# Attention, projections and output stage on eight cores: every product of the attention steps issued as two 64-row halves

### Which function is being tuned?

```python
x = L0_attn_x                                    # (4, 4096, 1024)
qkv = einsum('bsi,oi->bso', x, W_qkv)            # 16 heads of 64
Q, K = apply_rope(Q), apply_rope(K)
scores = einsum('bhqd,bhkd->bhqk', Q, K) / sqrt(64)
attn = softmax(where(causal, scores, -inf))
out = einsum('bhqk,bhkd->bhqd', attn, V)         # back to (4, 4096, 1024)
x = layernorm(x + einsum('bsi,oi->bso', out, W_o))
x_dq = clip(round(x / scale), -127, 127) * scale
x = layernorm(x + einsum('bsi,oi->bso', x_dq, ternary_weight - 1) + bias)
```

### What was edited?

Every matmul of the 288 steps is now 64 rows deep. A filler piece of eight 128-row matmuls becomes eight lower and eight upper halves. Two pieces, each with its own PSUM bank, are taken together: in way 0 the lower half of the one is issued beside the upper half of the other, and once all eight of these pairs are done, way 1 issues the remaining halves. Value products work the same way with the two heads: a first pass takes lower keys of one head beside upper keys of the other, and a second pass, one step later and after the "turn" to the other way, takes the rest. The exponentials so live a step longer, and have six buffers instead of four; the four raw-K buffers move into a part of attn_n that is not in use yet. The order of filler around an iteration's first steps and the order of VectorE's work there are adapted, and the filler is spread over the steps by a new table. The first 80 pieces, the transposes and the tail keep full depth.

```diff
+SLOTS, JOB = [], []          # (way, piece, k); way 2: a transpose, full depth
+    else:
+        _new = [(way, _p, k) for way in range(2) for k in range(NITEM[PIECES[_p][0]])]
...
+        _w = [{0: 0.6, 1: 1.4}.get(s - STEP0[UN[2 * s][0]], 1.0) for s in range(_c0, _c1)]
...
-        exp_b = [sb(f"exp_b{i}", [128, 1024], BF16) for i in range(4)]
+        exp_b = [sb(f"exp_b{i}", [128, 1024], BF16) for i in range(6)]
...
-            kraw = [sbp(f"kraw{i}", [128, 1024], BF16) for i in range(4)]
+        def kraw(n, e):
+            c = (2 * (n % 4) + e) * 2048 + 1536
+            return attn_n[:, c:c + 512]
...
+            def half(p, k, h):
+                kind, i, q, e = PIECES[p]
+                bank, r = bank_of(p), slice(h * 64, (h + 1) * 64)
+                place = dict(tile_position=(h * 64, 0), skip_group_check=True)
+                new = (h == 0) == (p == pair_of(p))
+                if kind == "K":
+                    mm = te.matmul(bank, w_k[q][r, k * 256 + e * 128:k * 256 + (e + 1) * 128],
+                                   x_T[i % 2][r, k * 512:(k + 1) * 512],
+                                   start=(new and k == 0), stop=(not new and k == 7), **place)
...
+            def slot(m):
+                way, p, k = SLOTS[m]
+                if way == 2:
+                    item(ITEM0[p] + k)
+                    return
+                if k == 0 and way == 0:
+                    ready(p)
+                    ready(p + 1)
+                    pairs[0] += 1
+                if k == 0 and way == 1:
+                    te.wait_ge(s_pair, pairs[0])
+                low, high = (p, p + 1) if way == 0 else (p + 1, p)
...
+                    half(low, k, 0)
+                    mm = half(high, k, 1)
+                if k == NITEM[kind] - 1:
+                    mm.then_inc(s_pc, 2) if way else mm.then_inc(s_pair, 1)
...
+            def turn():
+                way[0] = 1 - way[0]
+                te.wait_ge(s_way, turns[0])
+
+            def av(t, second):
...
+                for u in (2 * t, 2 * t + 1):
...
+                    for b, (t_, c0, nc_, off) in enumerate(blocks):
+                        for k in range(2):
+                            hh = k ^ way[0]
+                            r = slice(k * 64, (k + 1) * 64)
+                            w0 = t_ * 192 + hh * 64
+                            mm = te.matmul(pAS[hh][:, c0:512], v_run[bi][r, w0:w0 + 128],
+                                           exp_b[u % 6][r, hh * 512 + off:hh * 512 + off + nc_],
+                                           start=(n == 0 and not second),
+                                           stop=(second and n == NU[sl] - 1 and b == len(blocks) - 1),
+                                           tile_position=(k * 64, 0), skip_group_check=True)
+                    if second:
+                        mm.then_inc(s_av, 1)
+                    elif u % 2:
+                        mm.then_inc(s_way, 1)
+                        turns[0] += 1
...
             for s in range(NSTEP):
                 scores(2 * s)
                 scores(2 * s + 1)
-                swap = s >= 2 and first_unit(s - 1)
...
-                if s:
-                    av(2 * s - 2)
-                    av(2 * s - 1)
-                if not swap:
-                    for m in range(M[s], M[s + 1]):
-                        item(m)
+                if s and r == 0:          # first step of an iteration
+                    turn()
+                    av(s - 2, True)
+                    av(s - 1, False)
+                    for m in fill:
+                        slot(m)
+                    turn()
+                    av(s - 1, True)
+                elif r == 1:
+                    for m in fill:
+                        slot(m)
+                    av(s - 1, False)
+                else:
+                    if s:
+                        turn()
+                        av(s - 2, True)
+                        av(s - 1, False)
+                    for m in fill:
+                        slot(m)
...
-                    if u >= 4:
-                        sc.wait_ge(s_av, u - 3)
+                    if u >= 6:
+                        sc.wait_ge(s_av, u - 5)
```

More of the change, by code:

```diff
@@ L80 @@
 UPFRONT = 80
-MARKS = [(0, ITEM0[UPFRONT]), (72, ITEM0[120]), (156, ITEM0[160]), (NSTEP, ITEM0[NOVER])]
-M = []
-for (_s0, _m0), (_s1, _m1) in zip(MARKS[:-1], MARKS[1:]):
[L84 to L87, removed]
+SLOTS, JOB = [], []
+_p = UPFRONT
+while _p < NOVER:
+    if PIECES[_p][0] == "T":
+        _new = [(2, _p, k) for k in range(NITEM["T"])]
+    else:
+        _new = [(way, _p, k) for way in range(2) for k in range(NITEM[PIECES[_p][0]])]
+    JOB += [(len(SLOTS), len(SLOTS) + len(_new))]
+    SLOTS += _new
+    _p += 1 if PIECES[_p][0] == "T" else 2
+AT = {p: k for k, (way, p, n) in reversed(list(enumerate(SLOTS)))}
+MARKS = [(0, 0), (72, AT[120]), (156, AT[160]), (NSTEP, len(SLOTS))]
+M = [0]
+for (_s0, _m0), (_s1, _m1) in zip(MARKS[:-1], MARKS[1:]):
+    _jobs = [(b, e) for b, e in JOB if _m0 <= b < _m1]
+    _size = [max(e - b, 4) for b, e in _jobs]
+    _cut = [_s0 + (_s1 - _s0) * sum(_size[:k]) // sum(_size) for k in range(len(_jobs) + 1)]
+    for (_b, _e), _c0, _c1 in zip(_jobs, _cut[:-1], _cut[1:]):
+        _w = [{0: 0.6, 1: 1.4}.get(s - STEP0[UN[2 * s][0]], 1.0) for s in range(_c0, _c1)]
+        M += [_b + int((_e - _b) * sum(_w[:k + 1]) / sum(_w) + 0.5) for k in range(len(_w))]
+DONE = [[p for k in range(M[s], M[s + 1]) for way, p0, n in SLOTS[k:k + 1]
+         if (way, n + 1) in ((1, NITEM[PIECES[p0][0]]), (2, 2)) for p in ((p0,) if way == 2 else (p0, p0 + 1))]
+        for s in range(NSTEP)]
+ROPES = [[] for s in range(NSTEP + 1)]
+TAKES = [[] for s in range(NSTEP + 1)]
+for _s in range(NSTEP):
+    TAKES[_s if _s in END else _s + 1] += DONE[_s]
+    _r = [p for p in DONE[_s] if PIECES[p][0] == "Q" or PIECES[p][0] == "K" and PIECES[p][3] == 1]
+    for _i, _p in enumerate(_r):
+        ROPES[_s + 1 + (_i > 0)].append(_p)
 ON_ACT = [p < 80 or (piece[0] == "T" and piece[1] >= 10) for p, piece in enumerate(PIECES)]
@@ L179, in build_nc @@
         s_xT, s_cs = sems("s_xT", 2), sems("s_cs", 2)
-        s_pc, s_evA, s_evD = sem("s_pc"), sem("s_evA"), sem("s_evD")
+        s_pc, s_pair, s_evA, s_evD = sem("s_pc"), sem("s_pair"), sem("s_evA"), sem("s_evD")
         s_rc, s_rs, s_re, s_krot = sem("s_rc"), sem("s_rs"), sem("s_re"), sem("s_krot")
@@ L183, in build_nc @@
         s_kr, s_vr = sems("s_kr", 2), sems("s_vr", 2)
-        s_sc, s_exp, s_mask, s_av = sem("s_sc"), sem("s_exp"), sem("s_mask"), sem("s_av")
+        s_sc, s_exp, s_mask, s_av, s_way = sem("s_sc"), sem("s_exp"), sem("s_mask"), sem("s_av"), sem("s_way")
         s_ones, s_cp, s_ln, s_rec, s_an = sem("s_ones"), sem("s_cp"), sem("s_ln"), sem("s_rec"), sem("s_an")
@@ L418, in item @@
                     mm.then_inc(s_pc, 1)
+            pairs = [0]
+            def half(p, k, h):
[7 more added lines that the diff above has]
+                                   start=(new and k == 0), stop=(not new and k == 7), **place)
+                elif kind == "V":
+                    mm = te.matmul(bank, x_T[i % 2][r, k * 512 + q * 128:k * 512 + (q + 1) * 128],
+                                   w_v[e][r, k * 512:(k + 1) * 512],
+                                   start=(new and k == 0), stop=(not new and k == 7), **place)
+                elif kind == "O":
+                    mm = te.matmul(bank, attn_n[r, k * 2048 + i * 128:k * 2048 + (i + 1) * 128],
+                                   w_oT[r, k * 1024 + q * 512:k * 1024 + (q + 1) * 512],
+                                   start=(new and k == 0), stop=(not new and k == 7), **place)
+                elif k == 0:
+                    mm = te.matmul(bank, onesb[r, :], biasb[r, q * 512:(q + 1) * 512],
+                                   start=new, stop=False, **place)
+                else:
+                    mm = te.matmul(bank, xqT[i % 2][r, (k - 1) * 128:k * 128],
+                                   w_fT[r, (k - 1) * 1024 + q * 512:(k - 1) * 1024 + (q + 1) * 512],
+                                   start=False, stop=(not new and k == 8), **place)
+                return mm
@@ new lines, in half_q @@
+            def half_q(p, k, h, ic):
+                kind, i, q, e = PIECES[p]
+                r, part = slice(h * 64, (h + 1) * 64), k // 4
+                new = (h == 0) == (p == pair_of(p))
+                own = x_T[i % 2][r, ic * 512:(ic + 1) * 512].rearrange("p (t c) -> p t c", t=4)[:, :, 0:64]
+                return te.matmul(bank_of(p)[:, part * 256:(part + 1) * 256].rearrange("p (t c) -> p t c", t=4),
+                                 w_q[q][r, ic * 256 + part * 128:ic * 256 + (part + 1) * 128], own,
+                                 start=(new and ic == 0), stop=(not new and ic == 7),
+                                 tile_position=(h * 64, 0), skip_group_check=True)
@@ new lines, in pair_of @@
+            def pair_of(p):
```

(102 more changed lines are left out.)

### Where does the old version spend its time?

The page is one execution under the profiler, slowest core; times in us unless marked ns, Lnnn a source line. Parts: engine busy times, 40 slices in busy tenths (PEclk is TensorE's granted clock), DMA queues, the critical chain, the costliest instruction groups (busy, mean ns, idle before and its releaser), DMA issues.

```text
span 906.1 us, 16652 instructions; the slowest of 8 cores (895.6 to 906.1 us)
## 1 busy us (share of the span) xinstructions
PE 838.6 (93%) x4772; PEld 365.2 (40%) x4772; DVE 442.9 (49%) x914; ACT 666.6 (74%) x926; POOL 20.5 (2%) x42
## 2 busy tenths in 40 slices
PE   3899999889999999999999999999999999999787
PEld 1355455433443343334543333333333333333333
DVE  2233532667555446442555433654543454444686
ACT  1333333678887888888888888889988889889575
POOL 4000000000000000000000000000000000000000
PEclk9999999989999999999999999999999999999988
DMA  8998854845573446434347618412342404411122
GB/s 129 153 184 195 200 145 142 188 108 159 162 175 88 140 146 124 169 105 155 125 72 249 150 67 285 169 68 103 145 146 71 169 1 169 169 48 47 45 73 93
DMA packets 49721, 120.71 MB, mean 133 GB/s; under 512 B 3939, under 2 KB 34787, under 8 KB 45028
## 3 DMA queue, kind: packets, MB, share of 16 engines
q1 hardware_dynamic: 44164, 98.58, 32.8%
q0 software_dynamic: 5472, 21.07, 14.9%
HBM read 107.16 MB, written 33.55 MB: 155 GB/s over the span
## 4 chain that ended last, share of the span: by engine, by line
PE 74%; DMA 9%; issue 6%; DVE 4%; ACT 4%; POOL 1%; DVEq 0%; ACTq 0%; SPq 0%; another core or an unknown queue 0%; POOLq 0%
PE pAS L453 24%; PE pSC L430 15%; PE pFl L390 11%; PE pFl L386 7%; PE pFl L398 6%; DMA w_v<-wvT 5%; PE pFl L411 4%; ACT exp_b L568 4%; PE pFl L402 4%; DMA v_run<-v_scr 1%; PE pSC L411 1%; DMA q_run<-q_scr 1%; DVE avs L726 1%; DMA q_scr<-krot 1%; PE pSC L402 1%
## 5 line engine op out<-in xcount | busy, mean ns | idle before, releaser
L568 ACT ACTIVATE exp_b<-pSC 128x1024 bf16<-128x1024 f32 (+2 forms) x576 | 516.3, 950 | 92.4 <-PE pSC L430 87.3
L453 PE MATMUL pAS<-exp_b,v_run 128*128 128x512 bf16 (+7 forms) x1280 | 279.4, 345 | 14.9 <-DVE exp_b L748 7.7
L430 PE MATMUL pSC<-q_run,k_run 64*128 64x512 bf16 (+7 forms) x1280 | 185.5, 345 | 17.2 <-ACT exp_b L568 9.2
L453 PEld LDWEIGHTS pAS<-exp_b,v_run 128*128 128x128 bf16 x1280 | 98.2, 98 | 146.0 <-issue 78.8
L386 PE MATMUL pFl<-x_T,w_k 128*128 128x512 bf16 x512 | 124.8, 384 | 14.8 <-DMA x_T<-x_kvT 12.5
L430 PEld LDWEIGHTS pSC<-q_run,k_run 64*128 64x128 bf16 x1280 | 59.0, 93 | 168.2 <-issue 159.9
L390 PE MATMUL pFl<-w_v,x_T 128*128 128x512 bf16 x512 | 121.7, 379 | 0.9 <-DMA w_v<-wvT 0.9
L386 PEld LDWEIGHTS pFl<-x_T,w_k 128*128 128x128 bf16 x512 | 49.0, 99 | 72.5 <-issue 21.6
L642 DVE TENSOR_TENSOR rcos<-kraw,cs_b 128x1024 bf16<-128x1024 bf16 (+1 forms) x64 | 35.7, 559 | 82.0 <-ACT kraw L490 48.8
L390 PEld LDWEIGHTS pFl<-w_v,x_T 128*128 128x128 bf16 x512 | 48.9, 98 | 57.4 <-issue 2.9
L490 ACT CAST kraw<-pFl 128x512 bf16<-128x512 f32 x48 | 27.9, 586 | 58.0 <-PE pFl L386 35.4
(11 more groups left out here) (79 smaller groups left out, 437.8 us busy)
## 6 DMA issues: line engine op xcount, KB each, us to landing
v_scr<-v_stg SPq DMA_DIRECT2D x8, 1536.0 KB, 7.4
v_run<-v_scr SPq DMA_DIRECT2D x8, 1536.0 KB, 7.8
v_run<-v_scr SPq DMA_DIRECT2D x8, 1152.0 KB, 7.6
x_T<-x_kvT POOLq DMA_DIRECT2D x8, 1024.0 KB, 10.8
k_scr<-krot SPq DMA_DIRECT2D x32, 256.0 KB, 4.9
y<-x_own SPq DMA_DIRECT2D x16, 512.0 KB, 6.8
k_run<-k_scr SPq DMA_DIRECT2D x8, 1024.0 KB, 5.2
out<-y SPq DMA_DIRECT2D x16, 512.0 KB, 2.9
```

What stands on the lines that cost most here:

```text
L430: mm = te.matmul(pSC[u % 2][:, e * 512 + off:e * 512 + off + nc_], k_run[bi][r, t * 128:(t + 1) * 128], q_run[bi][r, c0:512], start=True, ...
L453: mm = te.matmul(pAS[hh][:, c0:512], v_run[bi][:, w0:w0 + 128], exp_b[u % 4][:, hh * 512 + off:hh * 512 + off + nc_], **place)
L568: sc.activation(exp_b[u % 4][:].rearrange("p (e c) -> p e c", e=2)[:, :, 0:w], pSC[u % 2][:].rearrange("p (e c) -> p e c", e=2)[:, :, 0:w] ...
```

### What were the times without the change?

| | |
|---|---|
| time, median of 3 runs (lowest to highest) | 908.63 us (903.88 to 951.16) |
| time of the profiled execution | 907.73 us |
| its span, slowest core (all cores) | 906.1 us (895.6 to 906.1) |
| PE busy (matmuls) | 838.6 us, 93%, 4772 |
| PEld busy (weight loads) | 365.2 us, 40%, 4772 |
| ScalarE busy | 666.6 us, 74% |
| VectorE busy | 442.9 us, 49% |
| granted TensorE clock, by core | 0.988 to 0.997 |
| chain that ended last, by engine | PE 74%, DMA 9%, issue 6%, DVE 4%, ACT 4% |

### Faster or slower?

Run time went up by 5.8%.

The changed kernel took 958.17 us (median of 4 runs, 957.32 to 961.44) beside 907.27 us of the kernel before (median of 4, 903.88 to 951.16): a ratio of 1.058 (95% interval 1.053 to 1.063), slower by about 51 us. Its profiled execution took 961.44 us, with a span of 959.8 us. The ratios of the experiments are to the kernel before on the same chip. Some executions took 5 to 13% longer than the others of their kernel (one of the kernel before, two of the four with the value passes alone), and the ratios leave these out.

A forecast was written before the change was run, and what follows sets the result against it. TensorE was taken to set the pace in the 288 attention steps. Saving 63 us, less 10 us of drains, 10 us of weight loads and 7 us of ScalarE waits, nets 36 us: 872 us, between 846 and 902 us.

The forecast's parts named there:

- changes between 64-row and 128-row matmuls cost 0.22 us a step: TensorE in the 288 attention steps: two depth changes of 0.14 and 0.08 us vanish, saving 63 us, all on the path.
- pairs of halves stream, with their weight loads hidden: TensorE in the steps: streaming columns stay the same in number; doubled weight loads hide behind 512 columns.
- The rival that the prediction named as the strongest: TensorE steps: a pair takes 0.25 us, not 0.22; ten cost 0.3 us more, about 930 us; slower by over 2%: 0.13.
- the filler pairs cost only a drain between their two ways: Filler in the steps: some 62 pairs drain between their two ways, about 0.17 us each, 10 us lost.
- narrow tiles cost 10 us by their weight loads: Ends of the 32 iterations: doubled weight loads are not hidden behind narrow tiles, 10 us lost by estimate.
- some waits move to ScalarE, 7 us: ScalarE in the steps: about 95% full once a step shortens to 2.20 us, so some waits move there, 7 us lost.
- nothing else is added: Whole kernel: projections and tail keep their time; 27 us of losses are all that is set against the 63 us.
- the clock stays as it was: Attention steps: shares were read at full granted clock, and no term was given for a change of clock.

The follow-up runs named there:

- short takes and half exponentials: Both kernels, VectorE taking 64 of 512 columns (or an eighth per head), ScalarE half the exponential columns: 871.98 us kernel before, 870.39 us changed kernel.

### Why was the prediction wrong?

It forecast 872 us, between 846 and 902, and faster with a chance of 0.70. The kernel took 958 us, 1.058 x the kernel before. The main cause is the hand-over of PSUM banks: two filler pieces are computed side by side and fill both filler banks at the same time, so TensorE stands still ahead of the next pair until VectorE has emptied both. In the steps this costs 55.4 us where the kernel before lost 1.0 us. With VectorE's takes cut to an eighth of their columns (0.22 us each instead of 0.69, the rest of the outputs left out) the changed kernel took 920.81 us, 37 us less, while the same cut is worth only 3 us in the kernel before. With the filler back at full depth and only the value products in two passes it took 919.42 us, 1.011 x.

- **That changes between 64-row and 128-row matmuls cost 0.22 us a step and that the change removes them: right, a little too large.** It read this off one step of the kernel before as 0.14 + 0.08 us, 63 us in all. Where nothing else made TensorE wait, each change cost 0.10 us, some 574 of them 57.3 us; 2.2 us are left in the changed kernel. With short takes and half exponentials in both kernels, a full step took 2.37 us before and 2.16 us in the changed kernel. Scores in the step that was read also waited 0.05 us for something else, and the other change was read 0.02 us too short. The Trainium skill, "TensorEngine Tiling (Array Packing)", section Key Properties, says that changing the tiling mode drains TensorE; the trace agrees in that each change shows a gap, here of 0.10 us.
- **That pairs of halves stream, with their weight loads hidden: right.** Ten pairs of 512 columns take 2.16 us, 0.216 us each, with twenty weight loads. The rival that the prediction named as the strongest, a pair at 0.25 us, did not happen. Its sum was wrong as well: 0.3 us more in each of 288 steps is 86 us, which makes 958 us and not the 930 us that it gave. That the kernel measured 958 us is coincidence; the time went elsewhere.
- **That the filler pairs cost only a drain between their two ways, 62 x 0.17 = 10 us: here it failed.** The term left out what comes at the end of a pair, the wait for both banks: it put nothing there, and it measured 55.4 us. The kernel and its profile had everything for it: two filler banks, takes of 0.69 us each, with statistics of 0.69 us after each take of O and F. In most steps a pair is followed by 1.29 us of scores and value products (by less where the next pair starts in an iteration's second step, in which the filler comes ahead of the value products), while two takes need 1.3 us, or 2.1 us with the statistics between them. Ahead of some 41 of the 62 pairs VectorE began at once and its takes set the wait, 29 us in all; ahead of some 15 it began over 0.3 us late, behind other work, 21 us. The mean is close to 0.9 us a pair. The drain itself was mis-sized as well, and the 0.17 us had no row behind it: 43 changes of way come within a step and cost 0.34 us each, 14.6 us; the other 19 fall between two steps and cost nothing.
- **That narrow tiles cost 10 us by their weight loads: not shown.** Streaming and small gaps together grew by 4.3 us, and no run isolates narrow tiles.
- **That some waits move to ScalarE, 7 us: the right place, too small.** Gaps ahead of scores grew by 19.3 us. In the steps right after an iteration's start ScalarE has a logarithm of 0.41 us beside two exponentials of 1.94 us. In the third to sixth step of an iteration (the two longest query slots) its records cover 94 to 100% of the time in both kernels (medians), and these steps lasted 2.35 to 2.40 us in the mean before and 2.43 to 2.49 us in the changed kernel: there a faster TensorE only waits. An average share of 84% or 87% hid that these steps were full already, so that not all of the 63 us could be on the path. With short takes in both kernels the changed one was 15.6 us the slower (920.81 and 905.23 us), with half exponentials as well 1.6 us the faster (870.39 and 871.98 us, no difference beyond their intervals). So ScalarE holds back some 17 us, and it alone did not swallow the gain.
- **That nothing else is added: a smaller miss.** Gaps ahead of value products grew by 10.8 us, for which the prediction had no term. With the value products alone in two passes they grew by 4.7 us. The longest single waits there are for the copy of the value products out of PSUM at an iteration's end (up to 3.2 us). Why the pairs add the rest was not tested.
- **That the clock stays as it was, which the prediction took without saying so: nearly.** The granted clock of 700 to 880 us was 0.96 where the kernel before had 1.00 from 700 to 830 us. In the steps the lower level (1.2 GHz) was on record for 29.0 us a core against 4.7 us before. It goes with the new idle stretches: in the changed kernel with short takes it was 14.5 us, with the value products alone in passes 3.8 us. 24.3 us more at half speed cost at most some 12 us, and these lie inside the gaps counted above.

What stays open: how much of the 21 us ahead of which VectorE came late would go with another order of its work, and whether that order, or a third filler bank, would let the 55 us of depth changes come through. Neither was tried.

### What carries over to other kernels?

Two products side by side in the array end together, so their PSUM banks fall due together: with only two banks, double buffering is gone, and each hand-over costs the time of both takes less what TensorE can do meanwhile. Look also at the share of the next engine step by step and not in the average: where it is full already, nothing taken off TensorE comes through. Before trading a small cost of every step (0.10 us a change of depth) for fewer of them, count the banks, and put the takes of one whole pair on a time line beside what TensorE has to issue until the next. And test such a change by halves: here the paired filler with value products as before cost 8.4%, the value passes alone 1.1%, and both together 5.8%, because the depth changes go only when everything has the same depth.

### What did the runs show of the hardware?

- A change between 64-row and 128-row matmuls cost 0.10 us in each direction (median over the eight cores of the kernel before with short takes and half exponentials), 572 to 575 times in each kernel that kept both depths.
- A pair of 64-row matmuls over 512 columns, in different halves of the array and different banks, took 0.216 us again and again, as long as one 128-row matmul of that width (0.22 us between starts), in groups of eight and more.
- Waiting for the own last pair before the next way cost 0.34 us between two pairs, beyond their streaming.
- The Trainium skill, "TensorEngine Tiling (Array Packing)", section PSUM Bottleneck, warns that tiling speeds up TensorE but not the emptying of PSUM. This case agrees with that in direction: two takes of 0.69 us stood against a pair of pieces, and cutting them to an eighth of their columns (0.22 us) gave 37 us back.
